# A fused AdaLN and quantised-FFN kernel: the hand-written orders of all engines written anew

### Which function is being tuned?

```python
w_down = down_project[None] * (cond @ down_gamma)[:, None] + (cond @ down_beta)[:, None]
w_up   = up_project[None] * (cond @ up_gamma)[:, None] + (cond @ up_beta)[:, None]
y = relu(x @ w_down) @ w_up + x                       # 256 -> 64 -> 256

def act_quant(x):
    scale = 127.0 / clip(max(abs(x), axis=-1), 1e-05)
    return clip(round(x * scale), -128.0, 127.0) / scale
def weight_quant(w):
    scale = 1.0 / clip(mean(abs(w)), 1e-05)           # one mean over the whole matrix
    return clip(round(w * scale), -1.0, 1.0) / scale
def bitlinear(x, w, b):
    return einsum('bsd,fd->bsf', act_quant(rmsnorm(x)), weight_quant(w)) + b

out = x + bitlinear(gelu(bitlinear(y, w1, b1)), w2, b2)   # w1 (1024, 256), w2 (256, 1024)
```

### What does the change do?

No step is added or taken away and no step's instructions are altered, but for `keep_busy`: 20 dummy matmuls in place of 17, placed otherwise. What changes is the place of the steps in the lists of PE, ACT, DVE and POOL. SyncE's list of DMAs stays. The diff is cut to the opening and the end of the PE and DVE lists, nearly all of ACT's and all of POOL's; between them, PE and DVE keep the same kinds of moves (`add_x(k)`, `up(k)` and `largest_y(k)` some places earlier in relation to the hidden rows, and second-slot quantising later).

```diff
@@ -364,94 +364,95 @@
             down(0)
             keep_busy(2)
             up(0)
-            keep_busy(6)
+            keep_busy(8)
             weight_sum(0)
             down(1)
             transpose_q1(0)
-            keep_busy(3)
+            keep_busy(2)
             up(1)
+            keep_busy(2)
             first_layer(0, 0)
             transpose_inv(0)
             first_layer(0, 1)
+            weight_sum(1)
             add_bias(0, 0)
             down(2)
+            add_bias(0, 1)
             transpose_q1(1)
-            add_bias(0, 1)
             up(2)
-            weight_sum(1)
+            down(3)
+            up(3)
+            transpose_inv(1)
             first_layer(1, 0)
+            add_bias(1, 0)
+            up(4)
             first_layer(1, 1)
-            transpose_inv(1)
-            down(3)
-            add_bias(1, 0)
+            transpose_q2(0, 0)
             add_bias(1, 1)
-            transpose_q2(0, 0)
-            up(3)
+            up(5)
             transpose_q1(2)
-            sum_w2()
-            up(4)
+            transpose_q2(0, 1)
             transpose_inv(2)
             first_layer(2, 0)
-            transpose_q2(0, 1)
+            down(4)
             add_bias(2, 0)
+            sum_w2()
+            transpose_q2(1, 0)
             first_layer(2, 1)
-            transpose_q2(1, 0)
+            transpose_q1(3)
             add_bias(2, 1)
+            second_layer(0, 0)
             second_layer(0, 1)
-            transpose_q1(3)
-            up(5)
-            second_layer(0, 0)
...
+            transpose_q1(7)
+            second_layer(4, 0)
+            transpose_inv(7)
+            first_layer(7, 1)
             transpose_q2(5, 1)
-            transpose_q1(7)
-            add_bias(6, 1)
-            second_layer(5, 1)
-            transpose_inv(7)
+            add_bias(7, 1)
             first_layer(7, 0)
             add_bias(7, 0)
-            first_layer(7, 1)
-            add_bias(7, 1)
             second_layer(5, 0)
+            second_layer(5, 1)
...
@@ -564,82 +565,82 @@
             round_w1()
             relu(1)
             lower_w1()
+            copy_q1t(0)
             abs_sum_w2()
-            copy_q1t(0)
             copy_invt(0)
             square_y(1)
             gelu(0, 0)
             relu(2)
             gelu(0, 1)
+            round_w2()
             copy_q1t(1)
             square_y(2)
-            round_w2()
             copy_invt(1)
+            relu(3)
+            square_g(0, 0)
+            gelu(1, 0)
+            square_g(0, 1)
+            copy_q2t(0, 0)
+            gelu(1, 1)
+            copy_q1t(2)
             lower_w2()
-            gelu(1, 0)
-            copy_q2t(0, 0)
-            relu(3)
-            square_g(0, 1)
-            copy_q1t(2)
-            gelu(1, 1)
-            square_g(0, 0)
             copy_invt(2)
             square_y(3)
-            copy_q2t(0, 1)
+            square_g(1, 0)
             gelu(2, 0)
             copy_q2t(1, 0)
+            relu(4)
+            copy_q2t(0, 1)
+            copy_q1t(3)
             gelu(2, 1)
             square_y(4)
-            copy_q1t(3)
             square_g(1, 1)
             copy_invt(3)
-            square_g(1, 0)
+            square_y(5)
             copy_q2t(1, 1)
-            square_g(2, 1)
             gelu(3, 0)
             square_g(2, 0)
             copy_q2t(2, 0)
-            relu(4)
-            square_y(5)
+            square_y(6)
+            copy_q1t(4)
+            square_g(2, 1)
+            copy_invt(4)
+            gelu(3, 1)
             copy_q2t(2, 1)
-            gelu(3, 1)
-            copy_q1t(4)
-            square_g(3, 1)
-            copy_invt(4)
-            square_g(3, 0)
             copy_q2t(3, 0)
             gelu(4, 0)
-            square_y(6)
             copy_q1t(5)
+            square_g(3, 1)
+            copy_invt(5)
...
+            gelu(6, 1)
+            copy_q2t(5, 0)
+            gelu(6, 0)
+            copy_q1t(7)
             square_g(5, 0)
-            gelu(6, 0)
-            copy_q2t(5, 0)
-            copy_q2t(5, 1)
-            copy_q1t(7)
-            gelu(6, 1)
             copy_invt(7)
             square_g(5, 1)
+            gelu(7, 1)
+            copy_q2t(5, 1)
             gelu(7, 0)
-            gelu(7, 1)
             square_g(6, 0)
             copy_q2t(6, 0)
             square_g(6, 1)
             copy_q2t(6, 1)
-            square_g(7, 0)
             quantise_last()
             copy_q2t(7, 0)
+            square_g(7, 0)
             copy_q2t(7, 1)
...
@@ -840,10 +841,11 @@
 
             set_cond()
             scale_down()
+            split_b1(0)
             shift_down()
             scale_up()
             shift_up()
-            split_b1(0)
+            split_b1(1)
             add_x(0)
             largest_y(0)
             first_steps(-2)
@@ -861,112 +863,111 @@
             clip_w1(0)
             clip_w1(2)
             add_x(1)
-            split_b1(1)
+            abs_sum_w2()
             largest_y(1)
+            total_weights(1)
             first_steps(-1)
+            weight_scale(1)
             first_multipliers(-1)
+            inverse_weight_scale(1)
             quantise_y(1)
-            abs_sum_w2()
+            round_w2()
             largest_g(0, 0)
             add_x(2)
-            total_weights(1)
+            largest_g(0, 1)
             largest_y(2)
+            add_x(3)
             first_steps(0)
-            weight_scale(1)
-            first_multipliers(0)
-            inverse_weight_scale(1)
-            quantise_first(0)
-            quantise_y(2)
-            round_w2()
-            largest_g(0, 1)
             lower_w2()
             second_step(0)
+            first_multipliers(0)
+            quantise_first(0)
+            add_x(4)
+            largest_y(3)
+            second_multiplier(0)
+            quantise_y(2)
+            quantise_second(0)
+            largest_g(1, 0)
+            add_x(5)
+            first_steps(1)
             clip_w2(0)
+            first_multipliers(1)
             clip_w2(1)
-            second_multiplier(0)
-            add_x(3)
-            quantise_second(0)
-            largest_y(3)
-            largest_g(1, 0)
-            first_steps(1)
-            copy_w2_sums()
-            first_multipliers(1)
             quantise_first(1)
-            add_x(4)
             quantise_y(3)
             largest_g(1, 1)
+            largest_y(4)
+            copy_w2_sums()
+            largest_y(5)
             second_step(1)
             second_multiplier(1)
-            largest_y(4)
             quantise_second(1)
             largest_g(2, 0)
             first_steps(2)
+            combine(0, 1)
             combine(0, 0)
...
-            quantise_second(6)
+            largest_g(7, 1)
             largest_g(7, 0)
+            combine(5, 0)
             first_steps(7)
             combine(5, 1)
             first_multipliers(7)
-            combine(5, 0)
+            second_step(7)
             quantise_first(7)
-            largest_g(7, 1)
-            second_step(7)
             second_multiplier(7)
...
@@ -1084,31 +1085,31 @@
             p.memset(neg_offset[:], -OFFSET)
 
             first_scales()
+            weight_constants(0)
             first_weight_scale()
             inverse_parts(0)
-            weight_constants(0)
             dequantisers(-1)
             inverse_scale(1)
             inverse_parts(1)
-            add_b2(0)
+            weight_constants(1)
             dequantisers(0)
-            weight_constants(1)
-            add_b2(1)
             inverse_scale(2)
             inverse_parts(2)
+            dequantisers(1)
+            add_b2(0)
+            inverse_scale(3)
+            inverse_parts(3)
+            add_b2(1)
             add_b2(2)
             add_b2(3)
-            dequantisers(1)
-            inverse_scale(3)
-            inverse_parts(3)
             dequantisers(2)
             inverse_scale(4)
             inverse_parts(4)
             dequantisers(3)
             inverse_scale(5)
             inverse_parts(5)
+            add_b2(4)
             dequantisers(4)
-            add_b2(4)
             inverse_scale(6)
             inverse_parts(6)
             dequantisers(5)
```

More of the change, by code:

```diff
@@ L425, in _ @@
-            transpose_q1(5)
             add_bias(4, 1)
+            first_layer(5, 0)
+            add_bias(5, 0)
+            transpose_q2(4, 0)
+            first_layer(5, 1)
             transpose_q2(3, 1)
+            transpose_q1(6)
+            add_bias(5, 1)
             second_layer(3, 0)
[L429 to L435, removed]
@@ L436, in _ @@
-            transpose_q2(4, 1)
-            transpose_q1(6)
-            second_layer(4, 0)
             transpose_inv(6)
             first_layer(6, 0)
+            first_layer(6, 1)
+            transpose_q2(4, 1)
+            second_layer(3, 1)
+            add_bias(6, 1)
+            transpose_q2(5, 0)
+            add_bias(6, 0)
             second_layer(4, 1)
```

(70 more changed lines are left out.)

35 lines of the change are left out of this document (18 added, 17 removed).

### What does the profiler show before the change?

One profiled execution on the slowest core, in us unless ns is written; L12 is line 12 of the kernel. 1 busy time (PEld: TensorE's weight loads), 2 busy tenths in 40 slices (PEclk: granted clock), 3 DMA queues, 4 the chain that ended last, 5 costly groups with the idle time before them and its releaser, 6 DMA issues.

```text
span 82.9 us, 1692 instructions
## 1 busy us (share of the span) xinstructions
PE 68.6 (83%) x507; PEld 39.9 (48%) x507; DVE 71.6 (86%) x153; ACT 65.3 (79%) x127; POOL 44.1 (53%) x113
## 2 busy tenths in 40 slices
PE   4989717599799449899999999999999999948740
PEld 1533215034354134376666594484765662836730
DVE  2158859999899999999999999989999989999950
ACT  0601198838899997969999999999999999999600
POOL 6800007856459989970078183079604872975140
PEclk9999999999999999999999999999999999999999
DMA  0887999999300000000030200300030030002033
GB/s 26 260 296 265 405 342 425 427 415 382 125 4 4 0 12 0 4 0 0 0 126 9 116 11 0 127 0 8 0 127 0 0 127 0 12 21 106 0 127 127
DMA packets 3212, 9.18 MB, mean 111 GB/s; under 512 B 370, under 2 KB 882, under 8 KB 2820
## 3 DMA queue, kind: packets, MB, share of 16 engines
q1 hardware_dynamic: 3168, 9.05, 28.9%
q10 hardware_dynamic: 36, 0.04, 0.1%
HBM read 6.98 MB, written 2.10 MB: 110 GB/s over the span
## 4 chain that ended last, share of the span: by engine, by line
PE 42%; DVE 23%; DMA 10%; issue 8%; POOL 6%; ACT 4%; SPq 3%; DVEq 1%; POOLq 0%; ACTq 0%
PE out_ps L347 11%; DMA w<-w_t 10%; PE h L309 10%; DVE mx L650 7%; PE q2t_ps L333 6%; PE up_ps L279 5%; PE h L316 4%; DVE q L691 4%; DVE w2q L823 2%; POOL rms L1024 2%; PE out_ps L345 2%; PE q2t_ps L290 2%; DVE step L659 2%; DVE y L738 2%; DVE mx L655 2%
## 5 line engine op out<-in xcount | busy, mean ns | idle before, releaser
L650 DVE TENSOR_REDUCE mx<-g 128x1 f32<-128x1024 f32 x16 | 19.4, 1210 | 0.5 <-ACT g L513 0.3
L513 ACT ACTIVATE g<-h,deq 128x1024 f32<-128x1024 f32 x16 | 18.2, 1137 | 0.2 <-PE h L316 0.2
L521 ACT ACTIVATE junk<-g,sq_scale 128x1024 bf16<-128x1024 f32 x15 | 17.5, 1172 | 0.0
L309 PE MATMUL h<-w1q,q1t 128*128 128x512 f16 x64 | 16.0, 380 | 1.5 <-ACT q1t L537 1.5
L347 PE MATMUL out_ps<-w2q,q2t 128*128 128x256 f16 x112 | 14.4, 273 | 0.0
L691 DVE TENSOR_SCALAR q<-g,m 128x1024 f32<-128x1024 f32 (+1 forms) x16 | 13.1, 825 | 0.1
L1009 POOL TENSOR_TENSOR var<-ms,eps_w 128x2 f32<-128x2 f32 (+1 forms) x10 | 2.8, 278 | 19.4 <-ACT junk_y L531 10.1
L347 PEld LDWEIGHTS out_ps<-w2q,q2t 128*128 128x128 f16 x112 | 10.9, 98 | 1.6 <-issue 0.3
L993 POOL TENSOR_TENSOR xx<-xx,b 128x512 f32<-128x512 f32 x8 | 10.1, 1273 | 1.7 <-DMA b<-b_rows 1.6
L548 ACT ACTIVATE q2t<-q2t_ps 128x512 f32<-128x512 f32 x16 | 9.9, 617 | 1.4 <-PE q2t_ps L333 1.4
L333 PE MATMUL q2t_ps<-ident,q 128*128 128x128 f16 x128 | 9.7, 220 | 1.4 <-DVE q L691 1.4
(11 more groups left out here) (109 smaller groups left out, 113.2 us busy)
## 6 DMA issues: line engine op xcount, KB each, us to landing
xx<-x_both SPq DMA_DIRECT2D x3, 1024.0 KB, 14.0
w<-w_t SPq DMA_DIRECT2D x4, 512.0 KB, 9.3
out<-xx SPq DMA_DIRECT2D x7, 256.0 KB, 2.0
xx<-x_both SPq DMA_DIRECT2D x2, 256.0 KB, 4.9
xx<-x_both SPq DMA_DIRECT2D x1, 512.0 KB, 9.3
upk<-up_pack SPq DMA_DIRECT2D x1, 384.0 KB, 3.5
out<-xx SPq DMA_DIRECT2D x2, 128.0 KB, 1.8
dpk<-down_pack SPq DMA_DIRECT2D x1, 129.0 KB, 2.1
```

Of the source, the lines that this page charges most:

```text
L309: pe.matmul(h[s][:, cols], q1t[:, j % 2, s, c, :], w1q[:, c, cols], start=(c == 0), stop=False)
L513: a.activation(g[:, j % G_RING, s, :], h[s][:, :], ACT.Gelu, scale=deq[:, col:col + 1])\
L521: a.activation(junk[:, j % 2, s, :], g[:, j % G_RING, s, :], ACT.Square, scale=sq_scale[:, 0:1], accum_out=ms[:, col:col + 1]).then_inc(gs ...
L650: v.tensor_reduce(mx[:, col:col + 1], g[:, j % G_RING, s, :], AX.X, ALU.max, apply_absolute_value=True)\
```

### How fast was the old version?

| | before |
|---|---|
| median of three runs | 84.02 us (83.64 to 84.12) |
| the profiled execution | 84.57 us, of which 82.9 us lie between the first and the last instruction (the span) |
| PE busy | 68.6 us (83%) |
| DVE busy | 71.6 us (86%) |
| ACT busy | 65.3 us (79%) |
| POOL busy | 44.1 us (53%) |
| granted TensorE clock | 1.00 of 2.4 GHz over the whole span |
| DMA | 9.18 MB, all loads in the first 23 us |

### What was predicted before the run?

It took ScalarE, VectorE and TensorE as all full in the middle; 1.9 us from the middle and 1.0 from the tail bring 84.57 to 81.7, or 81.1 us against the median of 84.02; range 80.4 to 83.2.

### Faster or slower?

Run time went down by 3.9%.

The changed kernel takes 80.89 us (median of 4 runs, 80.80 to 81.03) where the kernel before takes 84.07 beside it: a ratio of 0.961, with a 95% interval of 0.954 to 0.969. On a second chip it was 80.93 us (6 runs) against 83.35, a ratio of 0.972 (0.968 to 0.975). So the gain is 3.2 us on one chip and 2.4 us on the other. The forecast was 81.1 us, range 80.4 to 83.2. Executions over 1.5% longer than the fastest of the same kernel are left out of all medians and ratios.

The account below looks back on a forecast made before the run.

Parts of the forecast that it names:

- took off 0.55 us: Whole time: the earlier profiled execution lay 0.55 us over its median, so the forecast went from 81.7 to 81.1 us.
- the prediction's walk: Hand walk through all four engine lists with the old trace's distances of starts; it put gelu(3, 0) at 41.2 us.
- the waits of 0.51 and 0.83 us: Middle: ScalarE stood at 32.31 and 36.05 us for results of TensorE; in the walk it waits nowhere behind 21 us.
- six closed gaps: Middle: each of some six closed gaps also gives 0.1 us of neighbours' overlap, moving the last gelu's end from 70.3 to 69.7.
- the 0.3 us of waiting: Opening: ScalarE still waits 0.3 us for add_bias(0, 1), in place of 0.24; added to the last gelu's end.
- 0.7 us of new holds: Middle: add_b2(1) to (3) hold first_steps(2) and second_step(2) for 0.3 to 0.4 us each; bounds 0 and 1.7 us.
- 1.2 us of idle time of VectorE: Middle: idle time in the 7 us behind the new holds, waiting for gelu(3, 1), so the holds cost nothing.
- A loss of 0.47 us: Opening: weight_constants(0) ahead of first_weight_scale delays the chain for inv; gelu(0, 0) starts at 19.57, not 19.10 us.
- Predicted 1.0 us: Tail: gain of 1.0 us, VectorE meeting the last gelus with nothing left over and square_g(7, 0) ending last at 75.3.
- take the gain back: Rival, middle: two or three new waits among full engines eat 1.3 to 1.9 us; 82.4 to 83.0 us; chance 0.26.
- The slower case: Rival: VectorE's late slabs hold ScalarE's list, about 0.9 us in each of pairs 2 to 6; 86.1 us; chance 0.10.
- The case of no change: Rival: additions hold as much as before (2.67 us), the tail alone pays for the opening's loss; 83.7 us; chance 0.06.

Follow-up runs that it names:

- e2: The kernel before without GpSimd's additions of b2 and without combine's wait for them (b2 left out of the result): 82.24 us, ratio 0.987.
- e5: The changed kernel with GpSimd's additions of b2 put back where the kernel before had them: 81.87 us, ratio 0.983.
- e1: The kernel before with only GpSimd's additions of b2 moved to the changed kernel's places: 83.43 us, ratio 1.0005.
- e3: The changed kernel without the additions of b2 (left out of the result): 81.65 us, ratio 0.981.
- p2: The changed kernel with one more VectorE instruction, a maximum over 128x1024, behind add_x(7): 82.35 us in the one run of four that counts.
- e8: e4b with relu(3) and relu(4) moved from ScalarE to VectorE: 80.33 us, ratio 0.960.
- e4b: The changed kernel with weight_constants(0) put back behind inverse_parts(0) on GpSimd: 80.40 us, ratio 0.965.
- a0: The changed kernel run again, beside other runs on one chip: 80.93 us, ratio 0.972 to the kernel before.
- e7: e4b with both split_b1 also moved out of the opening to later places: 81.07 us, ratio 0.968.
- e6: The changed kernel with the order of pair 7 undone on all engines: 81.29 us, ratio 0.975.

### Why was the prediction right, and where not?

*The number.* The median came 0.2 us below the forecast, and this closeness is partly luck. The working gave 81.7 us for the profiled execution, which took 80.85: it was 0.85 us too high, 0.41 at the first gelu and 0.56 in the middle, with the tail 0.08 too optimistic. Then it took off 0.55 us, by which the profiled execution of the kernel before lay over its median; the changed kernel's profiled execution lies at its median, so this term had nothing to stand for. On the second chip the gain was 2.4 us, not 2.9.

*The middle.* Predicted 50.1 us from first gelu to last (19.57 to 69.7), measured 49.54. The mechanism was right. gelu(3, 0) comes 21.63 us behind the first, as in the prediction's walk (41.2 less 19.57). ScalarE's work is the same, but 0.1 us for each of six closed gaps was too little an allowance: the busy time itself fell from 50.40 to 49.54, by 0.86; and the 0.3 us of waiting that was left in the sum didn't occur. The reason given, that the waits of 0.51 and 0.83 us go because VectorE's holds and the wait for w2 go, is supported by e2 and e5 for about half of the gain; e1 shows that moving the additions is of no use without the new order of VectorE.

*The additions.* 0.7 us of new holds were allowed for and said to cost nothing; it is one hold of 0.76 us, and e3 shows that it costs nothing in the stretch. The argument for it was wrong: it claimed 1.2 us of idle time of VectorE in the 7 us behind it, and in the 7 us behind 38.81 VectorE is busy for 6.93. It also claimed a lead like TensorE's; p2 and e8 show that VectorE's list is nearly as tight as ScalarE's. The timeline suggests, though no run tests it, that the hold at 37.9 us merely falls into a place with room: behind it come combines, a maximum and an add_x that nobody waits for.

*The opening.* A loss of 0.47 us (bounds 0 and 0.56) was right in kind and nearly in size. The constants take 0.92 us of the chain, since the first of them needs 0.55 us there where it took 0.26 in the earlier trace rows, but other steps of the chain got shorter, and net it is 0.40 us longer; between e4b and a0 it is 0.58, and 0.5 us in the time. That gelu(0, 0) came at 19.16 and not at 19.57 goes with the loads: the second half of w1 was there at 10.92 us, 0.4 earlier than in the profile before (11.31), and GpSimd's chain began 0.39 us earlier. The 0.9 us of VectorE at total_weights(1) (measured 0.81) were hidden as said.

*split_b1.* It was costed at nothing, behind w1's landing. That nearly holds, but not as written: VectorE waits 0.42 us for b1 at 5.5 us, and in a0 abs_sum_w1 starts at 11.25 us, half a microsecond behind ScalarE's half of the sum (10.75). The cover is the chain for inv. e7 shows what the early place buys, and the prediction had no word of it.

*The tail.* Predicted 1.0 us, measured 0.92, with square_g(7, 0) as the last release, as forecast. The step that it all comes from the order of pair 7 and from VectorE's late work holds for 0.4 us only (e6). The prediction looked for holds up to 34 us and not in the tail, where the additions held VectorE by another 0.5 us; e2 and e6 point to them for the rest.

*The rivals.* No wait of ScalarE is left in the middle, so it didn't take the gain back. The slower case gave a slab of VectorE a lead of 1.5 us over its copy; in p2 a slab that comes 1.5 us late costs ScalarE 1.0 to 1.15 us, so the lead was some 0.4 us, and that held for the case at hand because no slab came late. The case of no change has a slip in its sum: 84.02 with the opening's 0.47 and without the tail's 1.0 gives 83.5 us, not 83.7.

### What carries over to other kernels?

Where VectorE and GpSimd work side by side, look for instructions that take twice their twin's time, and see what GpSimd runs at that moment. Look to the end of the trace too: here 1.1 of 3.75 us of holds lay behind 56 us. Moving GpSimd's work was worth nothing here until VectorE's list was laid out for it, and one inserted instruction brought a hold back. When an engine is busy in all of a stretch, its start and its tail are what is left: here 0.5 us lay in two tiny GpSimd instructions ahead of the first gelu. And the engine that is busy all the time need not be the only bound: an instruction more on VectorE cost its whole length here, as one on ScalarE did.

### What did the runs show of the hardware?

The wait of a held instruction stands in its recorded duration and not as idle time ahead of it. A step of VectorE on one or three columns can wait for nearly all of a GpSimd addition: 0.92 us for 0.16 in the changed kernel, and 1.23 us at most (e1). The quantisations and the lowering that are held in the kernel before end 0.54 to 0.55 us behind the end of the addition, all four of them (25.53, 29.46, 57.63 and 74.51 us for 24.99, 28.92, 57.08 and 73.96). The additions get longer as well: three in a row take 4.19 us in e1 for 3.74, two take 2.76 in e5 for 2.50. Maxima over 1024 columns (1.21 us) and combines that read PSUM beside one tensor of SBUF (0.47 us) were never lengthened by an addition. In the other direction GpSimd's instructions on two columns took 0.76 in place of 0.20 us and a power 1.95 in place of 1.1 while VectorE scaled and squared (e3), and a product 0.94 in place of 0.20 at 73.31 us in the changed kernel. The product at 73.31 us ends at 74.25, VectorE's squares (72.97 to 74.19) just before it. That these squares, which read two operands from SBUF, lock GpSimd out agrees with the rule of the Trainium skill, page "SBUF — State Buffer", section "SBUF: two separate sides".
